# Plain passes that fetch each tile once, and rewritten stages between the passes of a graph network

**Profile.** One profiled execution on the slowest core, in us unless ns is written; L12 is line 12 of the kernel. 1 busy time (PEld: TensorE's weight loads), 2 busy tenths in 40 slices (PEclk: granted clock), 3 DMA queues, 4 the chain that ended last, 5 costly groups with the idle time before them and its releaser, 6 DMA issues. The chain is left out here.

```text
span 7237.7 us, 97535 instructions
## 1 busy us (share of the span) xinstructions
PE 4566.9 (63%) x17068; PEld 3313.9 (46%) x17068; DVE 4409.2 (61%) x15255; ACT 3078.1 (43%) x11915; POOL 4199.4 (58%) x4426
## 2 busy tenths in 40 slices
PE   3677777424444457677777467777779996454543
PEld 2444444213333346454454345444458885333332
DVE  2588788864444457778777667787851102554546
ACT  1577777400000014688787357777743331000000
POOL 0577777347777730777777067777720004777774
PEclk9777777667777778777777777777789998766666
DMA  3455555333333321444444344444445444333333
GB/s 109 149 165 160 165 160 165 113 93 105 105 105 105 105 66 72 136 139 136 138 139 137 111 130 139 136 139 138 136 132 171 169 164 126 105 104 105 105 105 93
DMA packets 446514, 918.24 MB, mean 127 GB/s; under 512 B 83768, under 2 KB 270405, under 8 KB 446181
## 3 DMA queue, kind: packets, MB, share of 16 engines
q0 software_dynamic: 211632, 594.38, 29.6%
q1 hardware_dynamic: 234565, 320.40, 13.4%
HBM read 721.94 MB, written 168.54 MB: 123 GB/s over the span
## 5 line engine op out<-in xcount | busy, mean ns | idle before, releaser
L714 POOL DMA_INDIRECT sb_a_rows<-gat_rows,sb_src_rows x2637 | 2517.1, 955 | 1457.9 <-issue 1258.2
L815 ACT ACTIVATE sb_a_rows<-sb_a_rows,sb_a_ex 128x65 f32<-128x65 f32 x10548 | 2546.9, 335 | 5.7
L785 PE MATMUL ps_a_psum<-sb_a_rows,sb_a_onehot 128*128 128x268 f32 x5274 | 2003.8, 528 | 392.1 <-DVE sb_a_onehot L827 215.6
L1073 PE MATMUL ps_a_psum<-sb_a_rows,sb_a_onehot 128*128 128x256 f32 x3516 | 1058.0, 469 | 1315.3 <-DMA sb_a_rows<-node_rows,sb_src_rows 738.8
L785 PEld LDWEIGHTS ps_a_psum<-sb_a_rows,sb_a_onehot 128*128 128x128 f32 x5274 | 1230.6, 255 | 922.1 <-DVE sb_a_onehot L827 643.1
L1073 PEld LDWEIGHTS ps_a_psum<-sb_a_rows,sb_a_onehot 128*128 128x128 f32 x3516 | 813.0, 241 | 1560.4 <-issue 1332.1
L1060 POOL DMA_INDIRECT sb_a_rows<-relation_rows,sb_rel_rows x879 | 833.5, 948 | 1024.6 <-ACTq L1050 757.1
L1104 DVE TENSOR_TENSOR sb_sums<-sb_sums,ps_a_psum 128x256 f32 x1758 | 735.3, 418 | 764.2 <-PE ps_a_psum L1073 745.8
L1060 POOL DMA_INDIRECT sb_a_rows<-node_rows,sb_src_rows x879 | 832.2, 947 | 447.3 <-issue 267.4
L846 DVE TENSOR_TENSOR sb_sums<-sb_sums,ps_a_psum 128x268 f32 x2460 | 1053.0, 428 | 36.4 <-PE ps_a_psum L785 22.5
L827 DVE TENSOR_SCALAR sb_a_onehot<-sb_iota_f,sb_place 128x128 f32<-128x128 f32 x2637 | 801.4, 304 | 37.1 <-issue 35.7
(11 more groups left out here) (192 smaller groups left out, 3392.0 us busy)
## 6 DMA issues: line engine op xcount, KB each, us to landing
relation_rows<-sb_rel_out SPq DMA_DIRECT2D x98, 1024.0 KB, 4.4
sb_a_turned<-edge_to_node SPq DMA_DIRECT2D x118, 480.0 KB
sb_a_rows<-gat_rows,sb_src_rows POOLq DMA_INDIRECT x2637
sb_a_places<-places_in_block SPq DMA_DIRECT2D x59, 480.0 KB
edge_to_node<-sb_a_turned SPq DMA_DIRECT2D x59, 480.0 KB
gat_rows<-sb_p_rows SPq DMA_DIRECT2D x21, 938.0 KB, 4.3
sb_f_own_rows<-gat_rows SPq DMA_DIRECT2D x21, 938.0 KB
sb_a_rows<-node_rows,sb_src_rows POOLq DMA_INDIRECT x879
```

Source lines behind the costliest of these rows:

```text
L714: pool.indirect_dma_start(out=G[:, q % SLOTS, k, :], out_offset=None, in_=g.table, in_offset=bass.IndirectOffsetOnAxis(ap=g.rows[:, q * K ...
L785: nc.tensor.matmul(p_sum[:, k % OHS, 0:ROW], onehot[:, k % OHS, :], G[:, b, k, :], start=True, stop=True).then_inc(summed, 1)
L815: last = act.activation(part, part, ACT.Copy, scale=ex[:, b, k * HEADS + h:k * HEADS + h + 1])
L1073: nc.tensor.matmul(p_sum[:, k % OHS, 0:DIM], onehot[:, k % OHS, :], G[:, b, k, :], start=True, stop=True).then_inc(summed, 1)
```

**Starting point.**

| stretch, about (us) | stage | what the trace shows |
|---|---|---|
| 0 to 229 | layout, load, first projection | one after the other |
| 229 to 1374 | first attention pass | 1.25 us from gather to gather |
| 1374 to 1521 | end of the first attention | VectorE 35.6 of 40 us |
| 1521 to 2633 | plain pass on node rows | 1.25 us from gather to gather |
| 2633 to 2892 | perceptron and projection | no engine alone |
| 2892 to 4025 | second attention pass | gathers |
| 4025 to 4191 | end of it, and projection | no engine half busy |
| 4191 to 5329 | third attention pass | gathers |
| 5329 to 6053 | end of it, relation transform | TensorE 40 of 40 us |
| 6053 to 7166 | plain pass on relation rows | 1.25 us from gather to gather |
| 7166 to 7238 | last normalisation, store | VectorE |

**Task.**

```python
def reference(x, src, dst, edge_type_16, edge_weight1, ...):
    # layer 0: graph attention, 4 heads of 64
    #   h = x @ W;  alpha = leaky_relu(a_src[src] + a_dst[dst]); softmax over the edges of dst
    #   out = segment_sum(softmax * h[src], dst) + bias
    x = _layernorm(x + _L0_gnn_ref(x, edge_index, ...), axis=-1)
    # layer 1: agg = segment_sum(h[src], dst); z = (1 + eps) * h + agg
    #   z = relu(z @ W1 + b1) @ W2 + b2;  relu(layernorm(z + h) * gamma + beta)
    x = _layernorm(x + _L1_gnn_ref(x, edge_index, ...), axis=-1)
    # layer 2: two graph attentions, with a relu between them
    x = _layernorm(x + _L2_gnn_ref(x, edge_index, ...), axis=-1)
    # layer 3: transformed = einsum('ni,rio->rno', h, weight), 16 relations
    #   out = segment_sum(transformed[rel_type, src] * norm, dst)
    x = _layernorm(x + _L3_gnn_ref(x, L3_gnn_weight, edge_weight1, src, dst, edge_type_16), axis=-1)
    return x
```

**Patch.** The plain pass fetches each of the 831 tiles once, into a ring of 57 tiles (it was a gather for each of the 879 steps, in three buffers of 15). A table in row 32 of `block_of` gives the ring slot of each step, one in row 64 how many tiles must have arrived; TensorE reads both into registers. The gathers go out by threes; one is held until the tile that it overwrites is surely used, and until the group four earlier has arrived. ScalarE passes arrivals on as one count. The second plain pass adds straight into `g.X`.

The layout, the load of x and the first projection become one stage, in which TensorE and ScalarE weave projected blocks between turned tables; the bias of the attention is added to x there. The projection no longer copies its input through a DMA, and has two row buffers. The ends of the attentions become three functions; weights are made once for all blocks, own rows have two buffers, and a bias is added to x a stage earlier or inside the copy of the turned block. In the first, ScalarE scales the own rows; there, in the perceptron and in the last normalisation ScalarE also applies the normalisation. Loops on the device are unrolled.

```diff
+HOLD, TB = 57, 3
+SLOT_ROW, NEED_ROW = 32, 64
...
-def lay_out_walk(nc, sem, g, src, dst, etype, weight):
+def lay_out_and_project(nc, sem, g, src, dst, etype, weight, x, W0, att_src, att_dst, bias):
...
+        def in_order(table, gate, project):
+            n = 0
+            for n in range(EARLY):
+                project(n)
+            for a in range(NARR):
+                table(a)
+                project(EARLY + a)
+            for c in range(CHUNKS):
+                gate(c)
+                for k in range(2):
+                    project(EARLY + NARR + 2 * c + k)
+            for n in range(EARLY + NARR + 2 * CHUNKS, BLOCKS + 2):
+                project(n)
...
-def aggregate(nc, sem, g, tag, table, rows, weights):
+def aggregate(nc, sem, g, tag, table, rows, weights, into):
...
-        G = sb.sb(f"{tag}_rows", [P, SLOTS, K, DIM], FP32)
+        G = sb.sb(f"{tag}_rows", [P, HOLD, DIM], FP32)
...
-                for q in range(BATCHES):
-                    pool.wait_ge(summed, q * K + K)
-                    for k in range(filled(q)):
+                for u in range(TILES // TB):
+                    old = (u + 1) * TB - 1 - HOLD
+                    if old >= 0:
+
+                        pool.wait_ge(summed, FREE + old + BLOCKS)
+                    if u >= 4:
+                        pool.wait_ge(arrived, (u - 3) * TB)
+                    for t in range(u * TB, (u + 1) * TB):
                         pool.indirect_dma_start(
-                            out=G[:, q % SLOTS, k, :], out_offset=None, in_=table,
-                            in_offset=bass.IndirectOffsetOnAxis(
-                                ap=rows[:, q * K + k:q * K + k + 1], axis=0))\
-                            .then_inc(rows_in[q % SLOTS], 16)
+                            out=G[:, t % HOLD, :], out_offset=None, in_=table,
+                            in_offset=bass.IndirectOffsetOnAxis(ap=rows[:, t:t + 1], axis=0))\
+                            .then_inc(rows_in[u % 4], 16)
+
+            @block.scalar
+            def _(act):
+
+                for u in range(TILES // TB):
+                    act.wait_ge(rows_in[u % 4], 16 * TB * (u // 4 + 1))
+                    act.sem_inc(arrived, TB)
...
-                    pe.wait_ge(rows_in[b], i * (16 * K) + 16 * filled(q))
+                for q in range(BATCHES):
+                    slot = loads(ENG.PE, SLOT_ROW, q * K, K, 0, HOLD - 1)
                     for k in range(filled(q)):
...
+                        s = q * K + k
+                        if k % TB == 0:
+                            need = pe.value_load(
+                                g.block_of[NEED_ROW:NEED_ROW + 1, s + TB - 1:s + TB],
+                                min_val=1, max_val=TILES)
+                            pe.wait_ge(arrived, need)
+                        pe.wait_ge(onehot_ok, s + 1)
+                        pe.wait_ge(added, s + 1)
                         nc.tensor.matmul(p_sum[:, k % OHS, 0:DIM], onehot[:, k % OHS, :],
-                                         G[:, b, k, :], start=True, stop=True).then_inc(summed, 1)
...
+                                         flat(G[:, bass.ds(slot[k], 1), :]),
+                                         start=True, stop=True).then_inc(summed, 1)
...
-                        acc = flat(g.sums[:, bass.ds(blk[k], 1), 0:DIM])
+                        acc = flat(into[:, bass.ds(blk[k], 1), 0:DIM])
...
+    def apply(self, act, n, a, z, y):
+
+        act.wait_ge(self.coef_ok, n + 1)
+        for b in range(a, z):
+            last = act.activation(y(b), y(b), ACT.Identity, scale=self.inv[:, b:b + 1],
+                                  bias=self.shift[:, b:b + 1])
+        last.then_inc(self.applied, 1)
...
+    def scale_on_scalar(self, act, c):
+
+        act.wait_ge(self.rows_in[c % 2], 16 * (c // 2 + 1))
+        a, z = self.cuts[c]
+        for k in range(z - a):
+            for h in range(HEADS):
+                i = (a + k) * HEADS + h
+                last = act.activation(self.T[:, c % 2, k, h * CH:(h + 1) * CH],
+                                      self.own_rows[:, c % 2, k, h * HC + 1:h * HC + 1 + CH],
+                                      ACT.Copy, scale=self.self_w[:, i:i + 1])
+        last.then_inc(self.scaled, 1)
...
             lambda: aggregate_attention(nc, sem, g, "a0", first=True),
-            lambda: finish_attention(nc, sem, g, "f0", a["L0_gnn_bias"], ALU.add, True),
-
-            lambda: aggregate(nc, sem, g, "a1", g.nodes, g.rows, None),
+            lambda: finish_first(nc, sem, g, "f0", ALU.add),
+
+            lambda: aggregate(nc, sem, g, "a1", g.nodes, g.tile_rows, None, g.sums),
...
-            lambda: aggregate(nc, sem, g, "a4", g.by_rel, g.rel_rows, g.edge_w),
+            lambda: finish_third(nc, sem, g, "f3", ALU.max, a["L3_gnn_weight"]),
+
+            lambda: aggregate(nc, sem, g, "a4", g.by_rel, g.tile_rows, g.edge_w, g.X),
             lambda: last_norm(nc, sem, g, out),
```

More of the change, by code:

```diff
@@ L267, in _, with table @@
+                pe.wait_ge(tiles_ok, 1)
+                for a in range(0, STEPP, 512):
+                    z = min(a + 512, STEPP)
+                    last = nc.tensor.matmul(p_wraps[:, a:z], ones[0:BLOCKS, :], wrapped[0:BLOCKS, a:z],
+                                            start=True, stop=True)
+                last.then_inc(wraps_ok, 1)
+                in_order(table, gate, project)
             @block.scalar
             def _(act):
-                n = 0
-                for a in range(NARR):
-                    out = (g.rows, g.rel_rows, g.place, g.edge_w, g.follows, g.starts, g.ends)[a]
+                def table(a):
@@ L277, in _, with gate, project @@
                                        ACT.Copy).then_inc(saved, 1)
+                def gate(c):
+                    pass
+                def project(n):
+                    if n < BLOCKS:
+                        pr.copy(act, n)
+                    if n >= 2:
+                        pr.evacuate(act, n - 2)
+                act.wait_ge(first_in, 16)
+                pr.load_weights(act)
+                for c in range(GROUPS):
+                    z = min((c + 1) * GROUP, BLOCKS - 1)
+                    act.dma_start(g.X[:, c * GROUP:z, :],
+                                  x[c * GROUP * P:z * P, :].rearrange("(b p) d -> p b d", p=P))\
+                        .then_inc(x_in[c], 16)
@@ L311, in _ @@
                 first = rowf[:, :, 2 * P + 1:2 * P + 2]
-                rows_a, rel_a, place_a, w_a, foll_a, st_a, end_a = (arr[:, a] for a in range(NARR))
+                rows_a, place_a, w_a, st_a, foll_a, end_a, tile_a, rel_a = (arr[:, a] for a in range(NARR))
+                dve.tensor_copy(rows_a, srcs).then_inc(table_ok, 1)
+                for c in range(CHUNKS):
+                    last = dve.tensor_scalar(place_a[:, c, :], dsts[:, c, :], shift[:, c:c + 1],
+                                             None, ALU.add)
@@ L330, in _ @@
[L330 to L349, removed]
@@ L350, in lay_out_walk, with diagonals @@
-        with nc.Block() as block:
-            @block.vector
-            def _(dve):
+                w.step(dve, dve.tensor_scalar(on_first[:, :], pid[:, :], 0.0, None, ALU.is_equal))
+                def diagonals(c):
+                    for i, what in enumerate((small[:, 2], small[:, 0])):
+                        dve.tensor_scalar(diags[:, c % 2, i, :], g.ident[:, :], what[:, c:c + 1], None,
+                                          ALU.mult).then_inc(gate_diag, 1)
+                dve.wait_ge(const, 10)
@@ new lines, in stored, with turn, multiply @@
+    def stored(self, sp):
+        for i in range(2):
+            sp.wait_ge(self.put[i], 16 * ((GROUPS + 1 - i) // 2))
+    def turn(self, pe, n, y):
+        if n >= self.slots:
+            pe.wait_ge(self.copied, n - self.slots + 1)
+        for i in range(2):
+            last = self.nc.tensor.transpose(self.p_t[:, n % self.slots, i * P:(i + 1) * P],
+                                            y[:, i * P:(i + 1) * P], self.g.ident[:, :])
+        last.then_inc(self.turned, 1)
+    def multiply(self, pe, n):
+        pe.wait_ge(self.copied, n + 1)
+        if n >= self.y_slots:
+            pe.wait_ge(self.evac, n - self.y_slots + 1)
+        for i in range(2):
+            last = self.nc.tensor.matmul(self.p_y[:, n % self.y_slots, 0:HEADS * self.H66],
+                                         self.yT[:, n % self.slots, i * P:(i + 1) * P],
+                                         self.wx[:, i, :], start=(i == 0), stop=(i == 1))
+        last.then_inc(self.mult, 1)
@@ new lines, in copy @@
+    def copy(self, act, n, bias=None):
+        act.wait_ge(self.turned, n + 1)
+        if n >= self.slots:
+            act.wait_ge(self.mult, n - self.slots + 1)
+        to, of = self.yT[:, n % self.slots, :], self.p_t[:, n % self.slots, 0:DIM]
+        if bias is None:
+            act.activation(to, of, ACT.Copy).then_inc(self.copied, 1)
+            return
+        for i in range(2):
```

(199 more changed lines are left out.)

1065 lines of the change are left out of this document (511 added, 554 removed).

**Outcome.** The edit saved 5.1% of the run time.

The changed kernel takes 6870.79 us (6868.74 to 6871.14, 4 runs) against 7242.03 us for the kernel before (4 runs). The ratio is 0.9488, with a 95% interval of 0.9471 to 0.9504: 371 us less. The profiled execution has a span of 6869.1 us (7237.7 before).

What follows compares the result with a forecast made beforehand. It took GpSimd's gathers to bound the plain and attention passes, and engines taking turns the short stages; -130 (plain passes), -94, -52, -55, -44, -7 and -32 us sum to -414 us, giving 6830 us, range 6750 to 6930.

Steps and rivals of the forecast that it cites:

- The plain passes are paced by gathers, the ring holds, two passes give 130 us: Both plain passes: 48 fewer gathers at 1.25 us save 60 us each, a shorter tail another 5; the ring keeps pace.
- A feared slowdown by TensorE's register reads: Plain passes: TensorE, reading slots and thresholds from registers, paces them at 1.45 us a step; chance of ending slower 0.03.
- The total of 7270 us given for that case: Whole kernel if TensorE paces the plain passes: 2550 us instead of 2225 there, ends gaining less; chance of slower 0.03.
- The merged first stage gives 94 us: Layout, load and first projection: merged, 229 us becomes 135, as the projection used TensorE only after the layout ended.
- The end of the first attention falls from 147 to 95 us: Stage after the first attention: moving VectorE work to ScalarE and the bias away takes 147 us to 95 (-52).
- count only fill and drain beside it: End of the first attention: its time was taken as about 70 us of VectorE plus fill and drain.
- The perceptron falls from 259 to 215 us because three engines have about 150 us each: Perceptron stage: with applying moved to ScalarE, three engines have about 150 us each, so 259 becomes 215 (-44).
- The end of the second attention falls from 165 to 110 us: Stage after the second attention: without the copies it becomes TensorE's 84 us plus ends, 165 to 110 (-55).
- The ends beside it: End of the second attention: ends added to TensorE's 84 us to reach the forecast 110 us.
- Transform and last stage give 7 and 32 us: The TensorE-bound transform gains only its start (-7); the last stage drops the addition and overlaps scaling, 72 to 40 (-32).
- the prediction's remark that no engine is half busy in the end of the second attention: Before the change, after the second attention: no engine was said to be half busy.

**Why the time fell, and where the prediction was right and wrong.**

The main single cause of the 371 us is that each plain pass issues 831 gathers instead of 879. GpSimd's gathers set the pace of these passes at 1.25 us each, before and after. The two passes fell by 132 us together, and with 48 gathers per pass put back, into a buffer that nobody reads, the kernel was 119.5 us slower, at 6990.3 us. The 5 to 6 us of each pass that stayed gained with the gathers put back are left for the start on three tiles instead of fifteen. Next come the merged first stage (-101 us) and the end of the second attention (-83 us).

The prediction gave 6830 us with a range of 6750 to 6930 us, and the time of 6871 us lies in it. Its total is 41 us too good, and that is the remainder of larger misses with both signs: two stages took 25 and 62 us longer than forecast, one 28 us less. That the total came so close is in part luck.

- *The plain passes are paced by gathers, the ring holds, two passes give 130 us.* Right: 132 us, and GpSimd never waited more than 0.3 us for the ring. A feared slowdown by TensorE's register reads did not come: it was to cost 1.45 us a step, while GpSimd kept 1.25 us from gather to gather. TensorE did become busier in the pass on node rows, 598 us against 512 before, but that stayed hidden behind the gathers; its cause stays open. The total of 7270 us given for that case does not add up: 325 us more in the passes and the full 284 us less in the other stages make 7283 us.
- *The merged first stage gives 94 us.* Right in size, 101 us. Of them, weaving tables and blocks on TensorE gives 14: with the tables first and the blocks behind them the kernel took 6885.7 us. The traces put 43 us to the gap between TensorE's last layout product and its first projected block, most of it the load of x and the weights, 28 us to the projection's faster pace and 15 us to an earlier end of the layout; none of these was put back alone.
- *The end of the first attention falls from 147 to 95 us.* It took 120. The sum of VectorE's work was right (about 70 us of busy time is left); the step that failed was to count only fill and drain beside it. The loads of own rows (the projected rows of a group's own nodes) stand in SyncE's queue behind stores that wait for finished groups, so that ScalarE waits 38 us for them. With the loads two groups earlier in the queue the stage took 90 us and the kernel 6839.3 us.
- *The perceptron falls from 259 to 215 us because three engines have about 150 us each.* It rose to 277: the step that failed, by 62 us. ScalarE (148 us) and VectorE (139 us) came out about as forecast, but TensorE's term was too small: it was busy 177.5 us in this stage before and 187.8 us after, as the rows below show. And the sum took the engines to overlap. ScalarE works through its queue in order, and applying a normalisation stands there between the copies that TensorE needs next: 28 us of TensorE's waits lie in the layers. A square root whose variance comes late stands ahead of the projection's copies: another 31 us. With VectorE applying again the stage took 235 us and the kernel 6832.3 us, so the move to ScalarE cost 42 us and the rest of the rewriting gained 24; with only the root moved behind the projected group, the stage took 241 us and the kernel 6835.9 us.
- *The end of the second attention falls from 165 to 110 us.* It took 84. That the waits between groups would go was right; the term that was mis-sized is TensorE's busy time. 84 us is the sum of two groups of instructions that overlap (60.7 us of products and 22.9 of transposes); together they kept TensorE busy for 71.6 us before, when it stood still for 88 us in all, waiting for copied input, and was granted 0.66 to 0.83 in stretches of 20 us. Fed without gaps it is granted 1.00, and the same 294 instructions take 58.9 us. The ends beside it came to 25 us, as the forecast had it. Of the waits one of 13 us at the start is left, and a few short ones. The copies are not the only thing that went: VectorE waited 49 us for own rows before, through a single buffer, and 4 us after. No run put the copies or the single buffer back, so what each of them cost is not shown.
- *Transform and last stage give 7 and 32 us.* They gave 12 and 30.

The trace before shows these waits in two rows, TensorE for its input and VectorE for own rows in the end of the second attention:

```profile
PE ps_p_pt L505 <- DMA sb_p_y_in<-sb_sums: 88.0, 7, 26.8
...
DVE sb_f_t L1413 <- DMA sb_f_own_rows<-gat_rows: 49.2, 5, 10.6
```

The busy times of two whole stages, in the order stretch, length, PE (TensorE), PEld (its weight loads), DVE (VectorE), ACT (ScalarE), POOL (GpSimd), granted clock, DMA share, GB/s: the perceptron before and after, then the end of the second attention before and after.

```profile
2632.60:2891.60 259.00, 177.52 (x980) 149.92 (x980) 173.45 (x397) 104.20 (x358) 0.00 (x0) 0.84 0.16 57
...
2440.40:2717.10 276.70, 187.77 (x980) 156.17 (x980) 139.06 (x304) 148.40 (x456) 0.04 (x1) 0.83 0.10 30
...
4025.80:4192.40 166.60, 71.56 (x294) 54.71 (x294) 86.21 (x95) 37.39 (x147) 0.02 (x1) 0.73 0.39 123
...
3850.80:3934.70 83.90, 58.88 (x294) 47.59 (x294) 66.05 (x57) 48.40 (x196) 0.00 (x0) 0.85 0.53 169
```

So the prediction's remark that no engine is half busy in the end of the second attention holds for the stretch that it shows; over the whole stage VectorE was busy 86 of 167 us.

TensorE's start on the last tiles of a pass lies 2.8 us after the end of the last gather's slice (2435.0 to 2437.9 us), about as before (2.6 us). The Trainium skill, on its page "Perfetto Trace Analysis", section "DMA Instruction — SWDGE (GPSIMD)", says that this slice ends when the descriptors are written and not when the data has moved; the trace agrees.

**What to carry to other kernels.**

Where one engine's fixed cost per instruction sets the pace of a pass, count its instructions: each one left out is worth its whole period, and an experiment that puts them back as idle work shows it. Work that moves to a less busy engine is not free because that engine's busy sum has room: look at what stands behind it in that engine's queue, and whether something there waits for a late value. The same holds for a DMA queue in which a load stands behind a store that waits.

**What was not expected of the hardware.**

- In the end of the second attention, with gaps of about 11 us between groups, TensorE's granted clock changed between its two levels, 1.2 and 2.4 GHz, and was 0.66 to 0.83 of full speed on average in stretches of 20 us; fed without gaps, it was granted 1.00, 2.4 GHz, from 22 us after the stage's start to TensorE's last product. TensorE's idle time in the stage fell by 70 us (95.0 to 25.0) and its busy time by 13 us (71.6 to 58.9), so that taking waits away gave back more than the waits.
- Applying on ScalarE, with scale and offset read from memory, took 590 to 598 ns for 256 elements, where a plain copy of 256 elements took 380 to 384 ns; seven in a row took 3.54 us, 0.51 us each, against 407 ns on VectorE, seven of which took about 2.4 us. Scaling the own rows of one group takes ScalarE 6.8 us in 28 pieces, where VectorE took 2.0 us in one. The Trainium skill, on its page "ScalarE: Activation LUTs", section "What ACT_TABLE_LOAD costs", gives 186 ns + 0.833 ns for each element and about 93 ns for each operand that is read by pointer; for 256 elements and two operands that is an estimate of 585 ns, and the trace agrees with 590 to 598 ns.
- In the perceptron TensorE's busy time for the same 980 instructions fell with its waits: 187.8 us in the stage after the change, at a mean granted clock of 0.83; 173.7 us at 0.86 with applying back on VectorE; 172.4 us at 0.89 with only the square root moved.
